# Expert weights and padding loaded four experts at a time, in all pairs of blocks

## The chip, the cores and the metric

One NeuronCore of a Trainium2 chip runs the whole program. The metric is the device time of one execution in microseconds. Five engines run side by side: PE (TensorE), DVE (VectorE), ACT (ScalarE), POOL (GpSimd) and SP (SyncE, which here only issues transfers). They meet at semaphores. Sixteen DMA engines serve the transfers of all of them.

## What is computed

The reference is a transformer block on 64 sequences of 64 tokens, width 256: cross-attention to a latent context, then a mixture of 64 experts, eight for each token, with a shared expert.

```python
x = x + _L0_xattn_ref(_layernorm(x, axis=-1), ctx_512, Wq, Wkv_expand, Wout)
x = x + _L0_ffn_ref(_layernorm(x, axis=-1), router_w, gate_up_proj, down_proj, ...)

# in _L0_ffn_ref, h is (T, 256), T = 64 for a sequence
probs = jax.nn.softmax(jnp.dot(h, router_w.T), axis=-1)
top_vals, top_idx = lax.top_k(probs, 8)
comb = jnp.zeros((T, 64)).at[jnp.arange(T)[:, None], top_idx].add(top_vals / top_vals.sum(-1, keepdims=True))
for each expert e:
    g, u = jnp.split(jnp.dot(h, wgu[e].T), 2, axis=-1)
    acc = acc + jnp.dot(jax.nn.silu(g) * u, wd[e].T) * comb[:, e]
```

The experts' weights are 64 x 128 x 256 (gate and up) and 64 x 256 x 64 (down), in float32: 12 MB.

## The kernel before

The 4096 tokens are 32 blocks of 128 (two sequences). The program has three phases.

In the **routing phase** each block passes through a software pipeline of three steps: attention (steps i to i-2), second normalisation and router (i-2, i-3), and scattering of its rows to a buffer `dispatch` in DRAM, sorted by expert (i-3). `steps` runs it as a loop of two blocks an iteration on each engine; each engine's order within a step is written out by hand, and waits on semaphores join them. The pieces that matter here:

- VectorE's `normalise_2` (L1034) writes the normalised rows of block i-2 into one of two buffers `h2x` (tile `H`); ahead of it, it waits on `dispatched[s]`, that is for the scatters of the block two before, which read the same buffer. `weigh` (L988) writes the choice weights beside them.
- TensorE's `transpose_h2` (L491) transposes the rows for the router; `times_v` (L468), `shared_and_router` (L498), the next block's `project_k`, `transpose_xh`, `transpose_attn`, `project_q` (L402 to L420: L402, L395, L475, L420) and `project_v` (L411) follow, and `prefix` (L512, L513) counts the places in each expert's region. VectorE's `place` (L1026) turns them into row numbers.
- PoolE's `scatter_rows` (L854) issues eight indirect DMAs a block, each of 128 rows of 258 values.
- SyncE loads X two blocks ahead (L303) and the context of a block (L309), the latter after `v_made`, the projection of v two blocks before. Behind every second context load, it issues the loads of expert weights into `WGU` and `WD`, which stay in the on-chip memory for the whole program, and of the padding: rows with weight 0 and no destination that fill the gaps between the experts' regions (32 of them) and nine tiles for spilt rows. All these loads share SyncE's queue.

The **expert phase** takes 160 pairs of 128-row tiles from `dispatch`, runs two experts' matmuls on them and scatters the weighted results. Its matmuls wait for all experts' weights (`experts_in`), and its loads of rows for all padding (`pads_in`). The **last phase** reads eight results for each token, sums them and adds X.

Of the kernel before, what the change touches and what calls it, by code (L numbers as in the profile page):

```python
# [24 lines left out]
P = 128  # L25
# [7 lines left out]
NB = TOKENS // P  # L33
E, I, TOPK = 64, 64, 8
# [27 lines left out]
def build(nc, x, ctxT, wq, wk, wv, wo, w8, sd, wgu, wd, consts, out):  # L62
# [5 lines left out]
    with ExitStack() as es:  # L68
        def sb(name, shape, dt=F32):
            return es.enter_context(nc.sbuf_tensor(name, shape, dt))  # L70

        def sem(name):
            return es.enter_context(nc.semaphore(name))
# [5 lines left out]
        WGU = sb("WGU", [P, E, KC, 2 * I])  # L79
        WD = sb("WD", [P, E, D])  # L80
# [45 lines left out]
        def cut(n):  # L126
# [30 lines left out]
        padding = sb("padding", [P, ROW])  # L157
# [42 lines left out]
        experts_in = sem("experts_in")  # L200
# [23 lines left out]
        padding_ready, pads_in, may_spill, spill_step, windows_step, windows_ready = (  # L224
            sem(n) for n in "padding_ready pads_in may_spill spill_step windows_step windows_ready".split())
# [34 lines left out]
        def early(i, n):  # L260

            return isinstance(i, int) and i < n

        def there(i):

            return not isinstance(i, int) or 0 <= i < NB
# [12 lines left out]
        def pair_there(m):  # L279
            return not isinstance(m, int) or 0 <= m < PAIRS  # L280

        def block_count(i, s):

            return (i - s) * 8 + 16
# [10 lines left out]
        @block.sync  # L295
        def _(sp):
            sp.dma_start(stage[:, 0:C_WIDTH], consts).then_inc(consts_in, 16)

            def load_x(i, s):
                if there(i):  # L300
                    if not early(i, 2):
                        sp.wait_ge(x_in[s], block_count(i, s) - 16)
                    sp.dma_start(X[:, i, :], xf.rearrange("(n p) d -> n p d", p=P)[i]).then_inc(x_in[s], 16)  # L303

            def load_context(i, s):
                if there(i):
                    if not early(i, 2):
                        sp.wait_ge(v_made, i - 1)
                    sp.dma_start(CTX[:, s, :], ctxT[i]).then_inc(ctx_in[s], 16)  # L309

            def load(i, s):
                load_x(i + 2, s)
                load_context(i, s)

            load_x(0, 0)
            load_x(1, 1)
            load_context(0, 0)
            sp.dma_start(WK, wk).then_inc(weights_in, 16)
            sp.dma_start(WV, wv).then_inc(weights_in, 16)
            sp.dma_start(WQ[:, :, :], wq).then_inc(weights_in, 16)  # L320
            load_x(2, 0)
            sp.dma_start(WO[:, :, :], wo).then_inc(weights_in, 16)
            sp.dma_start(WE[:, :, :], w8).then_inc(weights_in, 16)
            sp.dma_start(SD, sd).then_inc(weights_in, 16)
            load_x(3, 1)
            load_context(1, 1)
            EPB = E // 8
            pairs_of = dispatch[0:E // 2 * PAIR_ROWS, :].rearrange("(g r) c -> g r c", r=PAIR_ROWS)
            sp.wait_ge(padding_ready, 2)
            for k in range(SPILLS + 1):  # L330
                sp.dma_start(dispatch[SPILL + (k - 1) * P:SPILL + k * P, :], padding[:, :]).then_inc(pads_in, 16)
            with sp.Fori(2, 2 + 16 - (2 - 1), 2) as i:
                load(i, 0)
                load(i + 1, 1)
                e = sp.snap((i - 2) * (EPB // 2))
                sp.dma_start(WGU[:, bass.ds(e, EPB), :, :], wgu[:, bass.ds(e, EPB), :, :]).then_inc(experts_in, 16)
                sp.dma_start(WD[0:I, bass.ds(e, EPB), :], wd[:, bass.ds(e, EPB), :]).then_inc(experts_in, 16)
                for k in range(4):
                    g = sp.snap((i - 2) * 2 + k)
                    sp.dma_start(pairs_of[g, 0:P, :], padding[:, :]).then_inc(pads_in, 16)  # L340
            with sp.Fori(18, NB - 2 - (2 - 1), 2) as i:
                load(i, 0)
                load(i + 1, 1)
            load_context(NB - 2, 0)
            load_context(NB - 1, 1)

            rows_of = [sp.alloc_register(f"rows{t}") for t in range(2)]

            def load_pair(m, s):
                if not early(m, NP):  # L350
                    sp.wait_ge(xT_made, m - (NP - 1))
                    sp.wait_ge(tags_ready, m - (NP - 1))
                sp.reg_load(rows_of, rtab[0:1, bass.ds(m * 2, 2)])
                for t in range(2):
                    r = sp.snap(rows_of[t], min_val=0, max_val=SPILL + (SPILLS - 1) * P)
                    sp.dma_start(xt[:, s, t, :], dispatch[bass.ds(r, P), :]).then_inc(xt_in[s], 16)

            sp.wait_ge(pads_in, 16 * (GAPS + SPILLS))
            for s in range(2):
                sp.wait_ge(dispatched[s], NB // 2 * 16 * TOPK)  # L360
            sp.wait_ge(rows_made, 2)
            sp.wait_ge(tab_ready, 1)
            for s in range(NP):
                load_pair(s, s)
            with sp.Fori(NP, FULL // 2 - (NP - 1), NP) as m:
                for s in range(NP):
                    load_pair(m + s, s)
            sp.wait_ge(windows_ready, 2)
            with sp.Fori(FULL // 2, PAIRS - (NP - 1), NP) as m:
                for s in range(NP):  # L370
                    load_pair(m + s, s)

            res_of = results.rearrange("(n p k) d -> n p k d", p=P, k=TOPK)
            for s in range(NP):
                sp.wait_ge(scattered[s], 32 * (PAIRS // NP))
            sp.wait_ge(gu_made, PAIRS)
            for s in range(NS):
                sp.dma_start(res[:, s, :, :], res_of[s]).then_inc(res_in[s], 16)
            with sp.Fori(NS, NB - (NS - 1), NS) as i:
                for s in range(NS):  # L380
                    sp.wait_ge(out_ready, i + (s + 1 - NS))
                    sp.dma_start(res[:, s, :, :], res_of[i + s]).then_inc(res_in[s], 16)
# [3 lines left out]
        def _(pe):  # L386
# [170 lines left out]
            pe.matmul(ps[0:1, 4, 0:FULL], columns[:, 1:2], within, start=True, stop=True).then_inc(rows_made, 1)  # L557
            pe.matmul(ps[0:1, 5, 0:FULL], columns[:, 3:4], within, start=True, stop=True).then_inc(rows_made, 1)

            pe.wait_ge(experts_in, 16 * 16)  # L560
            pe.wait_ge(tab_ready, 2)
            pe.wait_ge(windows_ready, 2)

# [4 lines left out]
            def load_experts(m, u):  # L568

                if pair_there(m) and u % 2 == 0:  # L570
                    pe.reg_load(experts[u // 2 % 2], etab[0:1, bass.ds(m * 2, 4)])
# [638 lines left out]
```

## Time and profile before

| | us |
|---|---|
| median of three timed runs | 1072.55 (1068.61 to 1074.66) |
| the profiled execution | 1066.07 |
| its span in the trace | 1064.2 |
| TensorE busy in it | 907.7 (85%) |
| PoolE busy | 586.5 (55%) |
| VectorE, ScalarE busy | 535.7 each (50%) |

The trace is of one execution; its times are from the start of its span. The busy shares are means over the three phases (routing to about 510 us, experts to about 970 us, the last phase behind it), and the change lies in the first. A granted clock of 1.00 is 2.4 GHz on TensorE, 0.50 is 1.2 GHz.

### The profile page before, as it was taken

How to read it: one execution, taken by the hardware profiler on the slowest of the kernel's cores; microseconds unless marked ns; L12 is line 12 of the kernel's file. 1: busy time of each engine (PE TensorE's matmuls, PEld its weight loads, DVE VectorE, ACT ScalarE, POOL GpSimd, SP SyncE). 2: the span in 40 equal slices, each digit the busy share in tenths (PEclk: the TensorE clock that was granted, in tenths of full speed). 3: DMA queues.
4: the chain of work that ended last, by engine and by line, in shares of the span. 5: the costliest groups of instructions: out<-in, count | busy, mean ns of one | idle time of the engine just before them, and what ended most of it. 6: DMA issues, size and time to landing. Idle time of an engine off the chain costs nothing.

```text
span 1064.2 us, 26541 instructions
## 1 busy us (share of the span) xinstructions
PE 907.7 (85%) x6957; PEld 714.0 (67%) x6958; DVE 535.7 (50%) x2076; ACT 535.7 (50%) x1474; POOL 586.5 (55%) x678
## 2 busy tenths in 40 slices
PE   5877887769798888874699999999999999993776
PEld 4755665557577676662577777777777777773564
DVE  2645554556467778756344344444344444332555
ACT  3745654556478878752255555555555555550000
POOL 0156444654367777766377777677777777771000
PEclk8978866787689999985799999999999999996989
DMA  4355424552323322222466666666666435647997
GB/s 130 104 161 166 124 81 142 165 151 90 111 92 102 113 102 92 99 76 85 145 194 192 189 193 191 185 198 191 188 195 188 120 99 186 190 149 294 421 421 313
DMA packets 98652, 176.38 MB, mean 166 GB/s; under 512 B 18496, under 2 KB 75200, under 8 KB 92992
## 3 DMA queue, kind: packets, MB, share of 16 engines
q1 hardware_dynamic: 66368, 100.48, 30.2%
q0 software_dynamic: 27648, 71.36, 19.4%
q10 hardware_dynamic: 4608, 4.20, 1.1%
q8 instruction: 14, 0.23, 0.1%
q14 instruction: 14, 0.11, 0.0%
HBM read 95.03 MB, written 85.37 MB: 170 GB/s over the span
## 4 chain that ended last, share of the span: by engine, by line
PE 57%; DMA 14%; POOL 13%; issue 8%; DVE 6%; SPq 1%; POOLq 0%; ACT 0%; DVEq 0%; ACTq 0%
PE ps L615 16%; PE ps L595 14%; POOL dispatch L854 12%; PE ps L583 9%; DMA WGU<-results 7%; DMA dispatch<-H,small 7%; PE ps L468 3%; PE ps L606 3%; PE ps L402 2%; PE ps L420 2%; DVE junk L1026 2%; PE ps L498 2%; PE ps L633 2%; PE ps L411 1%; PE ps L395 1%
## 5 line engine op out<-in xcount | busy, mean ns | idle before, releaser
L873 POOL DMA_INDIRECT results<-H,small x320 | 315.3, 985 | 140.4 <-issue 120.2
L854 POOL DMA_INDIRECT dispatch<-H,small x256 | 249.9, 976 | 113.8 <-issue 71.0
L1101 DVE COPY PT<-ps 128x512 f32<-128x512 f32 x160 | 110.6, 691 | 207.5 <-PE ps L583 207.4
L811 ACT ACTIVATE H<-ps,small 128x256 f32<-128x256 f32 x320 | 134.3, 471 | 113.1 <-PE ps L615 113.1
L615 PE MATMUL ps<-WD,SM 64*128 x640 | 180.3, 402 | 0.0
L595 PE MATMUL ps<-WGU,PT 128*128 x1280 | 169.9, 276 | 0.0
L595 PEld LDWEIGHTS ps<-WGU,PT 128*128 128x128 f32 x1280 | 156.4, 193 | 0.3 <-issue 0.3
L615 PEld LDWEIGHTS ps<-WD,SM 64*128 64x128 f32 x640 | 106.9, 186 | 40.9 <-issue 31.6
L583 PE MATMUL ps<-ident,wide 128*128 128x128 f32 x640 | 105.9, 288 | 11.6 <-DMA wide<-dispatch 11.6
L583 PEld LDWEIGHTS ps<-ident,wide 128*128 128x128 f32 x640 | 68.0, 142 | 64.6 <-issue 63.7
L792 ACT ACTIVATE SM<-ps 128x128 f32<-128x128 f32 x160 | 44.4, 278 | 122.0 <-PE ps L595 121.3
L633 PE MATMUL ps<-WGU,ident 128*128 128x256 f32 x256 | 67.0, 421 | 36.8 <-DMA WGU<-results 36.6
L633 PEld LDWEIGHTS ps<-WGU,ident 128*128 128x128 f32 x256 | 52.9, 211 | 50.9 <-issue 34.5
L1123 DVE TENSOR_TENSOR SM<-SM,ps 128x128 f32<-128x128 f32 x160 | 46.0, 288 | 61.3 <-ACT SM L792 56.0
L468 PEld LDWEIGHTS ps<-wide,PT 128*64 128x64 f32 x1024 | 66.3, 159 | 6.7 <-issue 6.7
L468 PE MATMUL ps<-wide,PT 128*64 128x34 f32 x1024 | 70.2, 244 | 0.0
L491 PE MATMUL ps<-ident,H 128*128 128x128 f32 x64 | 16.2, 340 | 62.5 <-DVE H L1034 62.3
L848 POOL CAST small<-small 128x8 int32<-128x8 f32 x32 | 6.4, 199 | 112.7 <-DVE junk L1026 111.1
L606 PE MATMUL ps<-ident,SM 128*64 128x128 f32 x320 | 61.1, 273 | 0.0
L483 PE MATMUL ps<-WO,attnT 128*128 128x256 f32 x128 | 43.6, 472 | 17.7 <-ACT attnT L690 17.7
L799 ACT COPY SM<-ps 64x256 f32<-64x256 f32 x160 | 58.6, 366 | 0.0
L1026 DVE SCALAR_TENSOR_TENSOR junk<-expertno,small 128x64 bf16<-128x64 f32 x256 | 55.7, 281 | 1.1
(160 smaller groups left out, 1357.7 us busy)
## 6 DMA issues: line engine op xcount, KB each, us to landing
wide<-dispatch SPq DMA_DIRECT2D x320, 129.0 KB
WGU<-results SPq DMA_DIRECT2D x32, 1024.0 KB, 17.2
WGU<-in_wgu_dram SPq DMA_DIRECT2D x8, 1024.0 KB, 5.8
dispatch<-padding SPq DMA_DIRECT2D x41, 129.0 KB, 8.2
results<-H,small POOLq DMA_INDIRECT x320
X<-in_x_dram SPq DMA_DIRECT2D x32, 128.0 KB, 2.3
WD<-in_wd_dram SPq DMA_DIRECT2D x8, 512.0 KB, 8.1
dispatch<-H,small POOLq DMA_INDIRECT x256
```

Source lines behind the costliest of these rows:

```text
L468: t = pe.matmul(pv_ps[seq, hp, :], PT[:, t_, seq], VBD[:, b, hp, :], start=True, stop=True)
L583: n = pe.transpose(ps[:, u % 2, (t * KC + c) * P:(t * KC + c + 1) * P], xt[:, u % NP, t, c * P:(c + 1) * P], ident[:, :])
L595: n = pe.matmul(ps[:, 2 + u % 2, t * 2 * I:(t + 1) * 2 * I], xTs[:, u % 2, t, kc, :], WGU[:, e, kc, :], start=(kc == 0), stop=(kc == KC - 1))
L606: n = pe.transpose(ps[0:I, 4 + u % 2, t * P:(t + 1) * P], hid[:, u % 2, t, :], ident[:, :])
L615: n = pe.matmul(ps[:, 6 + u % 2, t * D:(t + 1) * D], hTs[:, u % 2, t, :], WD[0:I, expert(u, t), :], start=True, stop=True)
L633: t = pe.matmul(ps[:, 2 + u // 2 % 2, 0:D], ident[:, :], res[:, u, k, :], start=(k == 0), stop=(k == TOPK - 1))
L799: act.copy(hTs[:, u % 2, :, :], ps[0:I, 4 + u % 2, 0:2 * P].rearrange("p (t r) -> p t r", t=2)).then_inc(hT_ready, 1)
L811: n = act.activation(eo[:, u % NP, t, :], ps[:, 6 + u % 2, t * D:(t + 1) * D], ACT.Copy, scale=row_weight[:, u, t:t + 1])
L854: pool.indirect_dma_start(dispatch, bass.IndirectOffsetOnAxis(posi[:, s, k:k + 1], 0), h2x[:, s, k, :], None).then_inc(dispatched[s], 16)
L873: pool.indirect_dma_start(results, bass.IndirectOffsetOnAxis(result_at[:, u, t:t + 1], 0), eo[:, u % NP, t, :], None, bounds_check=TOKENS ...
L1026: t = dve.scalar_tensor_tensor(junk[:, k, :], expertno[:, :], idxf[:, k:k + 1], pose, ALU.is_equal, ALU.mult, accum_out=posf[:, k:k + 1])
L1101: dve.tensor_copy(xTs[:, u % 2, :, :, :], ps[:, u % 2, :].rearrange("p (t k r) -> p t k r", t=2, k=KC)).then_inc(xT_ready, 1)
```

## The change

Before, SyncE loads the weights of eight experts and four pads in each of eight iterations (blocks 2 to 17), and then has a loop without them. After, one loop of 14 iterations (blocks 2 to 29) loads four experts and two pads in each; the two last loads of four experts, four pads, and the nine pads of the spill tiles (formerly at the very start) follow it. The total is the same. The wait ahead of the expert phase counts 32 transfers in place of 16. The diff:

```diff
--- before.py
+++ after.py
@@ -324,23 +324,29 @@
             sp.dma_start(SD, sd).then_inc(weights_in, 16)
             load_x(3, 1)
             load_context(1, 1)
-            EPB = E // 8
+            EPB = 4
             pairs_of = dispatch[0:E // 2 * PAIR_ROWS, :].rearrange("(g r) c -> g r c", r=PAIR_ROWS)
+
+            def load_experts(e):
+                sp.dma_start(WGU[:, bass.ds(e, EPB), :, :], wgu[:, bass.ds(e, EPB), :, :]).then_inc(experts_in, 16)
+                sp.dma_start(WD[0:I, bass.ds(e, EPB), :], wd[:, bass.ds(e, EPB), :]).then_inc(experts_in, 16)
+
+            def pad_gap(g):
+                sp.dma_start(pairs_of[g, 0:P, :], padding[:, :]).then_inc(pads_in, 16)
+
             sp.wait_ge(padding_ready, 2)
+            with sp.Fori(2, NB - 2 - (2 - 1), 2) as i:
+                load(i, 0)
+                load(i + 1, 1)
+                load_experts(sp.snap((i - 2) * 2))
+                for k in range(2):
+                    pad_gap(sp.snap(i - 2 + k))
+            for e in range((NB - 4) * 2, E, EPB):
+                load_experts(e)
+            for g in range(NB - 4, E // 2):
+                pad_gap(g)
             for k in range(SPILLS + 1):
                 sp.dma_start(dispatch[SPILL + (k - 1) * P:SPILL + k * P, :], padding[:, :]).then_inc(pads_in, 16)
-            with sp.Fori(2, 2 + 16 - (2 - 1), 2) as i:
-                load(i, 0)
-                load(i + 1, 1)
-                e = sp.snap((i - 2) * (EPB // 2))
-                sp.dma_start(WGU[:, bass.ds(e, EPB), :, :], wgu[:, bass.ds(e, EPB), :, :]).then_inc(experts_in, 16)
-                sp.dma_start(WD[0:I, bass.ds(e, EPB), :], wd[:, bass.ds(e, EPB), :]).then_inc(experts_in, 16)
-                for k in range(4):
-                    g = sp.snap((i - 2) * 2 + k)
-                    sp.dma_start(pairs_of[g, 0:P, :], padding[:, :]).then_inc(pads_in, 16)
-            with sp.Fori(18, NB - 2 - (2 - 1), 2) as i:
-                load(i, 0)
-                load(i + 1, 1)
             load_context(NB - 2, 0)
             load_context(NB - 1, 1)
 
@@ -557,7 +563,7 @@
             pe.matmul(ps[0:1, 4, 0:FULL], columns[:, 1:2], within, start=True, stop=True).then_inc(rows_made, 1)
             pe.matmul(ps[0:1, 5, 0:FULL], columns[:, 3:4], within, start=True, stop=True).then_inc(rows_made, 1)
 
-            pe.wait_ge(experts_in, 16 * 16)
+            pe.wait_ge(experts_in, 16 * 2 * (E // 4))
             pe.wait_ge(tab_ready, 2)
             pe.wait_ge(windows_ready, 2)
```

On SyncE, the start of the program before the change, from the last of the first loads to the loop (`dispatch<-padding` are the pads):

```order
L303 DMA X<-in_x_dram 128x256
L309 DMA WD<-in_ctxT_dram 64x128
L331 DMA dispatch<-padding 128x258 x9
L332 UNCONDITIONAL_BRANCH
L332 ISA
L303 ISA
```

After the change, at the same place on SyncE:

```order
L303 DMA X<-in_x_dram 128x256
L309 DMA WD<-in_ctxT_dram 64x128
L338 UNCONDITIONAL_BRANCH
L338 ISA
L303 ISA
```

The nine pads are gone from here. On SyncE, the loop body behind the two context loads, before the change (`WGU` and `WD` are the weights of eight experts):

```order
L336 DMA WGU<-in_wgu_dram 128x2048
L337 REGISTER_ALU
L337 DMA WD<-in_wd_dram 64x2048
L340 ISA
L340 DMA dispatch<-padding 128x258
L340 ISA
L340 DMA dispatch<-padding 128x258
L340 ISA
L340 DMA dispatch<-padding 128x258
L340 ISA
L340 DMA dispatch<-padding 128x258
```

And after it, on SyncE at the same place and on to what stands behind the loop:

```order
L331 DMA WGU<-in_wgu_dram 128x1024
L332 REGISTER_ALU
L332 DMA WD<-in_wd_dram 64x1024
L335 ISA
L335 DMA dispatch<-padding 128x258
L335 ISA
L335 DMA dispatch<-padding 128x258
L338 REGISTER_ALU
L338 COMPARE_AND_BRANCH
```

Each transfer of weights is half as wide, and two pads stand where four stood. Behind the loop, on SyncE, after the change:

```order
L338 COMPARE_AND_BRANCH
L331 DMA WGU<-in_wgu_dram 128x1024
L332 DMA WD<-in_wd_dram 64x1024
L331 DMA WGU<-in_wgu_dram 128x1024
L332 DMA WD<-in_wd_dram 64x1024
L335 DMA dispatch<-padding 128x258 x4
L349 DMA dispatch<-padding 128x258 x9
L309 DMA WD<-in_ctxT_dram 64x128 x2
```

Before the change the loop's end on SyncE led into a second loop of X and context loads alone:

```order
L332 COMPARE_AND_BRANCH
L341 UNCONDITIONAL_BRANCH
L341 ISA
L303 ISA
L303 DMA X<-in_x_dram 128x256
```

Four transfers of weights and 13 pads now stand between the loop and the context loads of blocks 30 and 31, with no wait among them.

## Rows read from the trace of the kernel before

**Rows 1.** The page, part 2: the granted clock of TensorE in 40 slices of the span.

```profile
PEclk8978866787689999985799999999999999996989
```

**Rows 2.** Windows (engines' busy time, then PEclk, DMA share, GB/s) of the routing phase.

```profile
295.84:321.64 25.80, 24.19 (x241) 19.31 (x241) 18.27 (x81) 18.86 (x52) 17.48 (x23) 0.86 0.29 100
321.64:415.50 93.86, 83.18 (x954) 65.39 (x953) 73.92 (x328) 76.45 (x209) 67.33 (x89) 1.00 0.31 103
415.50:439.10 23.60, 21.08 (x242) 16.52 (x240) 18.59 (x83) 19.29 (x54) 16.98 (x23) 1.00 0.27 93
```

**Rows 3.** Timeline of SyncE's issues (start, duration, what).

```profile
52.90 0.51 SPq L309 DMA_DIRECT2D WD<-in_ctxT_dram  x1
...
226.08 0.42 SPq L336 DMA_DIRECT2D WGU<-in_wgu_dram  x1
...
415.52 23.66 SPq L309 DMA_DIRECT2D WD<-in_ctxT_dram  x3
```

**Rows 4.** The page, part 6: DMA issues, KB each, us to landing.

```profile
WGU<-in_wgu_dram SPq DMA_DIRECT2D x8, 1024.0 KB, 5.8
...
dispatch<-padding SPq DMA_DIRECT2D x41, 129.0 KB, 8.2
...
WD<-in_wd_dram SPq DMA_DIRECT2D x8, 512.0 KB, 8.1
```

**Rows 5.** The chain that ended last, 220 to 256 us (start, duration, what).

```profile
220.87 1.07 POOL dispatch L854
...
229.86 9.12 DMA dispatch<-H,small
...
239.55 0.69 PE ps L491 x2
...
251.08 0.05 PE ps L512
...
255.70 1.07 POOL dispatch L854
```

**Rows 6.** Waits: who waited for whom, us in total, times, longest.

```profile
DVE H L1034 <- DMA dispatch<-H,small: 46.7, 10, 6.3
```

**Rows 7.** Timeline of PoolE and VectorE in an unloaded pair.

```profile
384.86 0.96 POOL L854 DMA_INDIRECT dispatch<-H,small  x1 [0.30 <-issue]
...
387.64 0.41 DVE L1034 TENSOR_SCALAR H<-X,small 128x256 f32 x1
```

**Rows 8.** The chain around three other places, and of one scatter alone.

```profile
290.82 0.43 PE ps L491 x2
...
300.69 0.05 PE ps L512
...
329.51 0.43 PE ps L491 x2
...
335.91 0.03 PE ps L512
...
443.76 3.31 DMA dispatch<-H,small
...
447.75 0.44 PE ps L491 x2
...
455.72 0.03 PE ps L512
...
508.01 2.56 DMA dispatch<-H,small
```

**Rows 9.** Windows (columns as in rows 2) around loads and around slow clock.

```profile
226.00:239.00 13.00, 5.92 (x69) 4.46 (x67) 5.15 (x34) 6.42 (x20) 9.41 (x12) 0.85 0.95 260
235.00:252.00 17.00, 12.45 (x71) 10.58 (x72) 6.11 (x23) 6.56 (x17) 6.21 (x8) 0.50 0.36 98
293.00:303.00 10.00, 10.00 (x42) 8.14 (x42) 4.84 (x33) 4.94 (x16) 7.21 (x9) 0.50 0.32 110
450.00:453.00 3.00, 3.00 (x15) 2.23 (x16) 1.57 (x7) 1.02 (x4) 2.08 (x4) 0.51 0.25 89
```

## The prediction

> **What bounds the kernel now.** Start with the page: the odd line is the granted clock of TensorE [rows 1]. It swings between 6 and 9 tenths over the first twelve slices and then holds at 9 for some, though the program repeats the same block 32 times (a slice is 26.6 us). Next read the stretches of the routing phase [rows 2]: two blocks take 23.6 us from 415.5 to 439.1 us, where no expert weights are loaded, at a clock of 1.00. SyncE's own rows give the loading stretch: the loads of experts go out right behind every second context load [rows 3]. From the context load at 52.90 us (block 5, whose pair carries the second load of experts) to the one at 415.52 us (block 29) lie 12 pairs of blocks in 362.6 us; seven of them carry a load, five do not. The change acts on these 12 pairs, and on the pair behind them.
>
> The chain of waits tells why a loading pair is long [rows 5]. PoolE issues a block's eight scatters of rows from 220.87 to 229.86 us; the last takes 9.12 us to land. Only then may VectorE overwrite the buffer they were read from (L1034), and TensorE's transpose of it (L491) comes at 239.55 us. PoolE's first scatter of the next but one block comes at 255.70 us. So one loading pair is 8.99 + 9.12 + 0.57 + 16.15 = 34.8 us: the scatters' issue (220.87 to 229.86), the last one's landing, VectorE's turn (to 239.55), and TensorE's and VectorE's way to the next scatter. VectorE waits for such landings 10 times, 46.7 us in all, 6.3 us at most [rows 6]; the seven loading pairs give one each, three are elsewhere. In the unloaded stretch L1034 starts 2.78 us after the last scatter's issue (387.64 - 384.86) and waits for nothing [rows 7]. A landing later than about 2.8 us is a stall, and it comes straight onto the chain.
>
> The stall has a second price. From 235 to 252 us the granted clock is 0.50, which is 1.2 GHz in place of 2.4 [rows 9]; the fall comes while TensorE sits idle for the landing. From L491 to L512 TensorE needs 11.53 us there (239.55 to 251.08), and 6.40 us in the unloaded stretch (329.51 to 335.91) [rows 5, 8]. So 5.1 us of a loading pair are clock. Take both away, and the pair's formula is 8.99 + D + 0.57 + (16.15 - 5.13) = 20.6 + D, D being the landing time of the last scatter; with D of 2.9 that is 23.5, which agrees with the unloaded 23.6. **The working formula is 20.6 + D + C**, C being the clock's price.
>
> **The change part by part.** (a) A load today is 1024 + 512 KB of weights and 4 x 129 KB of padding, 2052 KB [rows 4]; it becomes 1026 KB, 14 times in place of 8, counting what follows the loop. In the 12 pairs, all 12 now carry a load instead of seven.
>
> What is D then? Nothing in the trace shows a half load, so I bound it. Upper end: the queues moved 260 GB/s over 226 to 239 us [rows 9]; 1026 KB less is 3.9 us less, D = 9.1 - 3.9 = 5.2. Lower end: from the load's issue at 226.08 to the landing at 238.98 us are 12.9 us; a scatter with nothing in its way takes 2.6 (508.01 us, [rows 8]); the remaining 10.3 us halve, so it lands at 233.9 us, D = 4.0. The upper end keeps the scatters' own bytes whole, which I hold true, the lower one lets the queue drain in their favour. I take 4.5: a stall of 1.7 us in place of 6.3.
>
> And C? Three cases of TensorE held up shortly are there [rows 8]. At 290.82 us, behind a loading pair, L491 to L512 takes 9.87 us, 3.5 more than 6.40, and the clock is 0.50 from 293 to 303 [rows 9]. At 447.75 us, after a landing of just 3.31 us, it takes 7.97 us, 1.6 more, with the clock at 0.51 from 450 to 453. The long stall costs 5.1. So even half a microsecond of stall took the clock down once. I take the middle one, 3.5, and keep 1.6 and 5.1 as ends. Each of the 12 pairs: 20.6 + 4.5 + 3.5 = 28.6 us, 343.2 in all, against 362.6 [rows 3]: **-19.4 us**. Halving the load spares 6.2 us per pair in seven pairs, and costs about 5 in the five that had none. That is the trade.
>
> (b) Behind the loop stand two more loads and 13 pads, with no wait between them and the last loop load. Blocks 28 and 29 issue this load at about where 415.52 us is now; the pair there takes 23.6 us today [rows 2]. When its last scatter is issued, about 4 us behind the first load as now (229.86 - 226.08), some of the next loads are ahead of it as well, up to today's 2 MB; so D lies between 5.2, the upper end above, and today's 9.1. I take the middle, 7.2, with the full clock price: 20.6 + 7.2 + 5.1 = 32.9, **+9.3 us**. The pair behind a slow one pays too: 25.8 us from 295.84 to 321.64 in place of 23.6 [rows 2], **+2.2 us**. It stands once inside the 12 pairs today and then behind them. The contexts of blocks 30 and 31 are queued behind all this (SyncE issues them last). The three loads and 13 pads are 4.2 MB, the scatters of two blocks beside them 2.1 MB (16 of 129 KB), together 24 us at 260 GB/s; block 30 projects its context a pair of blocks later, 33 us by the sum above. So this costs nothing; if that cover is gone, it is at most the 13 pads' 6.4 us.
>
> (c) The nine pads in front go away. They are issued behind the weights and the first contexts for which TensorE starts, so I put this at 0; at best it is the 4.5 us that their 1161 KB take at 260 GB/s. The waits for all experts and all pads stand behind the last block's scatters, which still run at 508.01 us [rows 8], some 90 us behind the load at 415.52; 24 us of transfers are hidden there. 0.
>
> Sum: -19.4 + 9.3 + 2.2 = **-7.9 us**. The profiled execution is 1066.07 us (span 1064.2), 6.5 us under the median of 1072.55 of the three timed runs. I apply the difference to the median: 1072.55 - 7.9 = **1065 us**.
>
> One rule on the queues bears on D: the Trainium skill (DMA: Bandwidth & Descriptors, Queues, rings and completion order) says that each DMA engine takes turns between queues, a packet at a time. That speaks for scatters not waiting for the whole of the load; with D at 4.0 in every pair the sum would be 12 x 0.5 = 6 us lower. The measured 9.12 us shows that turns alone don't save them.
>
> **The rivals.** First, *the stall is too short to take the clock down*. For it: the unloaded stretch has small gaps every block and stays at 1.00 [rows 2]. Against it: 447.75 us, and 290.82 us, where no landing was late [rows 8]. Pairs of 20.6 + 4.5 = 25.1 us give 301.2, -61.4; the last pair 27.8, +4.2; sum -57, **1015 us**. The Trainium skill (TensorE: Matmul & The Clock Gate, HAM oscillation) tells of the same fall for longer idle gaps in a wait for DMA, and so would rather have it this way.
>
> Second, the other side: *the small stall brings the whole clock price in every pair*. If TensorE falls back at the start of the transpose, it stays slow to L420 as today. 20.6 + 4.5 + 5.1 = 30.2, 362.4 in 12 pairs, -0.2; with the +11.5 behind them +11.3, **1084 us**. It decides from 29.3 us a pair on ((362.6 - 11.5) / 12): with C at 5.1 a D of 3.6 is enough to lose. For it: the loading pair of rows 5 paid all of it, and a low first quarter in rows 1 says that the others did too. Against it: VectorE waited 6.3 us there, mine is 1.7.
>
> Third, *halving does not shorten the landing*, since scatters stand behind whatever part of the load is there. 20.6 + 9.1 + 5.1 = 34.8 us in every pair: +55, and +13.4 at the end, **1141 us**. Against it: 13 us of queues at 0.95 of their time [rows 9] are bytes, and half of the load's are gone; so I give it little.
>
> **How the numbers follow.** Forecast 0.46, within 1036 (D 4.0, C 1.6: 26.2 a pair, -48.2 + 11.5) and 1092 (D 5.2, C 5.1: 30.9 a pair, +8.2 + 11.5); clock stays 0.18; whole clock price 0.30; landing not shorter 0.06. Half a per cent, 5.4 us, is about what a measurement tells from no change. Faster: 0.28 of the forecast (it is on the edge of the bound) and 0.18. Same: 0.13 and 0.03 of the second rival. Slower: 0.05, 0.27 and 0.06. Range 1028 to 1092: it leaves out the inner part of the first rival, the third, and the far end.
>
> **What would show it.** L1034's waits for the scatters: about 16 instead of 10 (12 pairs, the one of the last loads, three elsewhere), 1.7 us each, and 4 to 6 near the last loads. Last scatters of a loading pair landing in 4 to 5 us. Pairs of context loads 28.6 us apart. The clock at 0.50 for 3 to 10 us in each pair from 60 us to the end of loading. Wrong would be: no wait at L1034 (D under 2.9), or L491 to L512 at 6.4 us in most pairs (first rival), or at 11.5 in all (second).

## The result

The changed kernel takes 1071.03 us (median of 20 runs, 1064.66 to 1076.19), the kernel before 1067.35 us (20 runs, 1058.08 to 1074.66; the three runs ahead of the prediction had 1072.55). The ratio is 1.0041, with a 95% interval of 1.0021 to 1.0061: by the ratio the change costs 4.4 us (2.2 to 6.5), where 7.9 us of gain were forecast.

The page of the changed kernel, its span, the first engine's busy time and the granted clock in 40 slices (compare [rows 1]):

```profile
span 1066.8 us, 26572 instructions
...
PE 931.9 (87%) x6957; PEld 734.2 (69%) x6958; DVE 536.6 (50%) x2076; ACT 535.4 (50%) x1474; POOL 585.7 (55%) x678
...
PEclk8988788887778778885799999999999999996898
```

The clock's dips are now shallower, and go on to the eighteenth slice; the 5 and 7 behind it stand in both kernels. Next, windows of the changed kernel with the columns of [rows 2]: from the context load of block 5 to that of block 29, and the pair behind it. The starts are in the second fence, SyncE's timeline.

```profile
53.35:408.87 355.52, 312.00 (x2858) 248.93 (x2856) 223.71 (x985) 229.79 (x625) 203.67 (x266) 0.79 0.38 119
408.87:441.30 32.43, 26.47 (x239) 21.10 (x239) 18.24 (x81) 18.86 (x51) 15.63 (x22) 0.78 0.76 196
```

```profile
53.35 0.51 SPq L309 DMA_DIRECT2D WD<-in_ctxT_dram  x1
...
408.87 0.51 SPq L309 DMA_DIRECT2D WD<-in_ctxT_dram  x1
...
412.08 0.36 SPq L331 DMA_DIRECT2D WGU<-in_wgu_dram  x1
...
416.45 7.63 SPq L349 DMA_DIRECT2D dispatch<-padding  x9
427.61 14.20 SPq L309 DMA_DIRECT2D WD<-in_ctxT_dram  x2
```

The 12 pairs take 355.5 us in place of 362.6, so 29.6 us each, where 28.6 were forecast. The next pair takes 32.4 us (forecast 32.9). Next are the waits of VectorE for the scatters (total, times, longest; compare [rows 6]), and the chain through one pair (compare [rows 5]):

```profile
DVE H L1040 <- DMA dispatch<-H,small: 27.8, 14, 3.8
```

```profile
164.01 1.07 POOL dispatch L860
...
172.97 4.47 DMA dispatch<-H,small
...
177.46 0.42 DVE H L1040
...
178.00 0.69 PE ps L497 x2
178.69 3.16 PE ps L474 x32
...
189.53 0.05 PE ps L518
...
194.17 1.07 POOL dispatch L860
```

The last scatter lands in 4.47 us in place of 9.12; VectorE's wait is 1.57 us here, in place of 6.26. But from the transpose (L497, which was L491) to the prefix (L518, was L512) TensorE still takes 11.53 us (178.00 to 189.53), exactly as in [rows 5], with its matmuls at 1.2 GHz. A window of that stretch shows the granted clock of 0.50:

```profile
179.00:190.00 11.00, 11.00 (x67) 9.54 (x67) 4.17 (x17) 5.85 (x16) 5.59 (x8) 0.50 0.26 87
```

The routing phase as a whole: the last scatter of all is issued at 508.34 us, against 508.01 [rows 8]. The pieces are +0.4 (start) - 7.1 (12 pairs) + 9.3 (the pair behind them, 32.4 against 23.2 between 415.52 and 438.68) - 2.3 (the rest), 0.3 us in all. The traced span is 2.6 us longer, and 2.3 of these lie behind the routing phase, where nothing was changed; one execution of each can't split the 4.4 us further.

### The profile page after: what moved, and what is told of

Read it like the earlier page. It is cut to its first block, busy times and chain, and to the rows that moved or that the text cites. A ratio compares the mean times of both kernels' runs of the same rounds, so it can differ in the third digit from the quotient of the medians.

```text
span 1066.8 us, 26572 instructions
## 1 busy us (share of the span) xinstructions
PE 931.9 (87%) x6957; PEld 734.2 (69%) x6958; DVE 536.6 (50%) x2076; ACT 535.4 (50%) x1474; POOL 585.7 (55%) x678
## 4 chain that ended last, share of the span: by engine, by line
PE 61%; DMA 14%; POOL 10%; issue 7%; DVE 6%; SPq 1%; POOLq 0%; DVEq 0%; ACT 0%; ACTq 0%
PE ps L621 16%; PE ps L601 14%; POOL dispatch L860 10%; PE ps L589 9%; DMA WGU<-results 7%; DMA dispatch<-H,small 6%; PE ps L474 4%; PE ps L612 3%; PE ps L426 3%; PE ps L408 3%; DVE junk L1032 2%; PE ps L504 2%; PE ps L417 1%; PE ps L639 1%; PE ps L401 1%
## 5 line engine op out<-in xcount | busy, mean ns | idle before, releaser
L474 PEld LDWEIGHTS ps<-wide,PT 128*64 128x64 f32 x1024 | 70.0, 167 | 6.4 <-issue 6.4
L474 PE MATMUL ps<-wide,PT 128*64 128x34 f32 x1024 | 74.0, 251 | 0.0
L854 POOL CAST small<-small 128x8 int32<-128x8 f32 x32 | 6.3, 196 | 107.7 <-DVE junk L1032 106.6
L497 PE MATMUL ps<-ident,H 128*128 128x128 f32 x64 | 15.7, 332 | 44.5 <-DVE H L1040 44.1
```

Source lines behind the costliest of these rows:

```text
L474: t = pe.matmul(pv_ps[seq, hp, :], PT[:, t_, seq], VBD[:, b, hp, :], start=True, stop=True)
```

## The experiments

Two questions were open: is it the granted clock that eats the gain in landing, or do the bytes themselves take their time; and does a load cost the same wherever it is put?

### TensorE kept busy through the wait (e_fill)

```diff
+ pe.wait_ge(pt_ready, ...)
+ if s == 0:
+     for _ in range(16):
+         pe.matmul(ps[:, 7, 0:2 * P], identb[:, :], causalb[:, :], start=True, stop=True)
  pe.wait_ge(h2_ready, i + 1)
- pe.wait_ge(pt_ready, ...)
```

The wait on `pt_ready` moves ahead of the one on `h2_ready`, the matmuls stand between them, in even steps alone. (This diff and the following ones are shortened.)

> The changed kernel with 16 bf16 matmuls of 256 columns on TensorE ahead of its wait for the normalised rows, in even steps alone, into a part of PSUM that the transposes then overwrite. Theory A (a stall of 1.2 to 2.9 us costs mostly through the granted clock, 3.5 to 5 us a pair): the clock stays at 1.00 in the loading stretch, the waits of VectorE for scatters stay (1 to 3 us each), pairs take 25 to 26.5 us in place of 29.6, the kernel is 35 to 50 us faster than the changed one, so 0.955 to 0.97 of the kernel before. Theory B (the time is the transfers' own; the slow clock only goes along with it): pairs stay near 29.6 us or grow by the matmuls' 1.7 us, the kernel is 0 to 20 us slower than the changed one.

Measured: 1027.14 us, ratio 0.9644 (0.9592 to 0.9696), 44 us faster than the changed kernel. Its windows (first the loading stretch, then 11 us right behind a wait of 1.91 us, as the window of the changed kernel above lies behind one of 1.57):

```profile
52.00:370.00 318.00, 282.70 (x3106) 223.26 (x3104) 228.94 (x1017) 235.42 (x640) 208.31 (x271) 0.98 0.44 136
166.58:177.58 11.00, 10.24 (x119) 8.18 (x119) 8.71 (x39) 8.55 (x22) 6.43 (x9) 1.00 0.30 99
```

VectorE's timeline, first and last wait for scatters of the 12 pairs:

```profile
64.91 0.41 DVE L1043 TENSOR_SCALAR H<-X,small 128x256 f32<-128x256 f32 x1 [3.44 <-DMA dispatch<-H,small]
```

```profile
349.02 0.41 DVE L1043 TENSOR_SCALAR H<-X,small 128x256 f32 x1 [2.22 <-DMA dispatch<-H,small]
```

At this last wait the matmuls run from 346.66 to 348.58 us. The clock is 0.98 over the stretch (0.80 in the changed kernel), though the waits are no shorter: 1.6 to 3.4 us in all 12 pairs. Behind one of the 12 (2.22 us, at 242.75) the clock fell even so, and TensorE's way to the prefix took 9.69 us. Eleven pairs lie between the two rows: 25.8 us each. Theory A holds; a pair costs 29.6 - 25.8 = 3.8 us more when TensorE idles through its stall.

### The same on the kernel before (b_fill)

```diff
# the loop of the routing phase, split so that only its first part has the matmuls
- with eng.Fori(5, NB - 3 - (2 - 1), 2) as i:
+ with eng.Fori(5, 17 - (2 - 1), 2) as i:      # 56 matmuls of 256 columns in even steps
+ with eng.Fori(17, NB - 3 - (2 - 1), 2) as i: # none
```

> The kernel before with 56 bf16 matmuls of 256 columns (about 6 us) on TensorE ahead of its wait for the normalised rows, only in the seven even steps whose wait is the long one behind a load, and none afterwards. Theory A (the granted clock is a price of its own beside the stall): loading pairs take 29 to 31 us in place of 34.8, the kernel is 25 to 40 us faster (0.963 to 0.977), and the changed kernel with its 16 matmuls (0.964) is level with it or up to 15 us faster: the gain in landing that the change brings is real, and is seen once the clock is taken out. Theory B (the change brings no gain in landing worth the name): this kernel is clearly faster than the changed one with matmuls, by 10 us or more (under 0.955).

Measured: 1031.39 us, ratio 0.9675 (0.9617 to 0.9732), level with e_fill's 0.9644; the medians are 4.3 us apart. L1034 (here L1042) comes at 66.63 us and, six loading pairs on, at 241.63: 29.2 us a pair, with waits of 5.3 to 6.1 us. In the kernel before the same six pairs go from 66.26 to 273.48 us, 34.5 each. So 5.4 us a pair were the clock's in the kernel before, which paid them seven times; the changed kernel pays about 4 twelve times.

### The load behind the scatters (b_phase, a_phase)

```diff
  with sp.Fori(4, ..., 2) as i:
      load(i, 0)
      load(i + 1, 1)
+     sp.wait_ge(place_ready, i - 2)
      # the load of experts and pads
```

`place_ready` counts PoolE's first instruction behind each block's scatters (L854 in a_phase). Blocks 2 and 3 and their load stand ahead of the loop, without the wait.

> The kernel before, with one wait more: SyncE issues each load of eight experts and four pads only when PoolE has issued the eight scatters of the block that is under way (about 5 us later than now). Theory A (what costs is that the load is put in front of the last scatter of a block): with 11.75 us until the next block's last scatter, most of the 2 MB is gone by then; the last scatters land in 2.5 to 5 us, loading pairs take 24 to 29 us in place of 34.8, the kernel is 40 to 80 us faster, 0.93 to 0.96. Theory B (what costs is the bytes, whenever they come): pairs stay at 33 to 36 us, ratio 0.99 to 1.01.

> The changed kernel with the same wait: each load of four experts and two pads goes out when PoolE has issued the scatters of the block under way. Theory A (place of the load): no last scatter has the load in front of it, all land in under 3.5 us, no stall and no fall of the clock up to block 28; pairs of 23.5 to 24.5 us, only the load behind the loop costs 5 to 13 us; 0.93 to 0.95 of the kernel before. Theory B (bytes): pairs stay at about 29.6 us, ratio 1.00.

Measured: b_phase 1013.77 us, 0.9513 (0.9463 to 0.9563); a_phase 1004.57 us, 0.9420 (0.9370 to 0.9470). In a_phase, the timelines of SyncE and PoolE around one load, and the windows from 61 to 226 us, with six loads in them:

```profile
154.50 0.35 SPq L331 DMA_DIRECT2D WGU<-in_wgu_dram  x1
...
155.72 0.97 SPq L335 DMA_DIRECT2D dispatch<-padding  x2
...
171.96 0.51 SPq L309 DMA_DIRECT2D WD<-in_ctxT_dram  x1
```

```profile
153.14 0.96 POOL L866 DMA_INDIRECT dispatch<-H,small  x1 [0.30 <-issue]
154.10 0.21 POOL L854 COPY H<-places 128x8 int32<-128x8 int32 x1
...
164.88 0.96 POOL L866 DMA_INDIRECT dispatch<-H,small  x1 [0.30 <-issue]
...
176.61 0.96 POOL L866 DMA_INDIRECT dispatch<-H,small  x1 [0.30 <-issue]
```

```profile
61.00:226.00 165.00, 145.54 (x1682) 114.43 (x1666) 129.76 (x573) 133.73 (x365) 116.97 (x151) 1.00 0.48 148
```

The load goes out at 154.50 us, behind the last scatter at 153.14, and has 10 us until the next block's last one, at 164.88. L1046 shows no wait from 85 to 215 us and its starts are 23.4 to 23.6 us a pair apart; the clock is 1.00. So in these pairs neither the bytes nor the number of loads cost anything; their place ahead of a last scatter does. What a_phase still pays is the bunch behind the loop: VectorE waits 4.72 us (366.33), and the context load queued behind the bunch takes 13.23 us to land, so that TensorE needs 13.51 us from the transpose to the prefix. With 2 MB at once (b_phase) two waits at the first scatters (1.1 and 1.8 us) and three later ones of 1.6 to 2.3 us are left. All but the one of 1.1 us stand ahead of a step at the slow clock.

### The bunch behind the loop undone (a_tail)

```diff
+ for k in range(SPILLS + 1):            # ahead of the loop again
+     sp.dma_start(dispatch[...], padding[:, :])
  ...
  load_context(NB - 2, 0)
  load_context(NB - 1, 1)
+ for e in range((NB - 4) * 2, E, EPB):  # the last two loads and four pads: behind the contexts
+     load_experts(e)
```

> The changed kernel with its end undone: the nine pads for spilt rows are again at the start, and the last two loads of four experts with their four pads go out behind the context loads of blocks 30 and 31. If the bunch behind the loop costs what the prediction gave it (9.3 us for its pair), that pair falls from 32.4 us to the 29.6 of the others, and the kernel is 3 to 6 us faster than the changed one, about 0.999 of the kernel before. If the last load merely moves its stall to the next pair, there is no difference to the changed kernel (1.004).

Measured: 1086.24 us, 1.0185 (1.0132 to 1.0238), 15 us *slower* than the changed kernel; both forecasts missed. The chain (start, duration, what):

```profile
410.78 5.11 DMA dispatch<-H,small
...
441.57 8.81 DMA dispatch<-H,small
451.64 3.16 PE ps L474 x32
...
514.80 2.44 DMA dispatch<-H,small
```

The loop's last load (issued at 407.03) costs its pair a landing of 5.11 us, and the two loads behind it, now in front of the scatters of a later block, cost a second stall: 8.81 us to land, a wait of 7.32, and the slow clock behind it (L474 takes 3.16 us). The last scatter of all is 6.5 us later than in the changed kernel (514.80 against 508.34). In the bunch, three loads share one stall. The other 9 us of the median are not explained by this trace, whose execution (1074.94) is the fastest of this kernel.

### The pads alone (a_pads)

```diff
+ load_experts(0)
+ for g in range(E // 2):   # all 32 pads of the gaps with the first load
+     pad_gap(g)
  # the later iterations load weights only
```

> The changed kernel with all 32 pads of the gaps put into the first iteration (before the first scatters), so that each later load is 768 KB of weights alone in place of 1026 KB. Theory A: the last scatter lands sooner, in 3.3 to 4 us in place of 4.1 to 5.4, VectorE waits 0.3 to 1.2 us; a stall that short pays the clock only in some pairs: pairs of 25 to 28.5 us, 15 to 45 us faster than the changed kernel (0.96 to 0.99 of before). If the clock falls at any stall at all: pairs of 28.5 to 29 us, 5 to 12 us faster than the changed one (0.993 to 0.999).

Measured: 1019.73 us (1008.91 to 1031.34), 0.9586 (0.9529 to 0.9642), 51 us faster than the changed kernel, more than expected. The profiled execution is the fastest. VectorE at one wait, and the windows around it:

```profile
183.99 0.41 DVE L1041 TENSOR_SCALAR H<-X,small 128x256 f32 x1 [0.32 <-DMA dispatch<-H,small]
```

```profile
172.00:186.00 14.00, 11.87 (x144) 9.49 (x144) 11.05 (x44) 11.42 (x32) 10.25 (x13) 1.00 0.49 153
```

PoolE issued the last scatter at 180.76, 3.2 us before L1041 starts; in the changed kernel it is 4.5. A quarter of the load's bytes, in rows of 1032 bytes, were two thirds of what it kept the scatters waiting beyond the 2.6 us of [rows 8]. But for one, the waits of this trace in the loading stretch are 0.16 to 0.42 us, and behind none of these did the clock fall; behind the one of 1.43 us (232.70) it did, and L498 to L519 took 9.96 us. Why the pads weigh more than their bytes is not shown: their rows are short, and they write to DRAM as the scatters do, and no run varied one without the other. The Trainium skill (DMA: Bandwidth & Descriptors, Queues, rings and completion order) has the engines take turns between queues, a packet at a time. The result is not against it, but no run here varied the row length alone.

### Everything put where no scatter is behind it (best, best_fill)

```diff
+ load(2, 0); load(3, 1)
+ for e in range(0, 12, EPB): load_experts(e)
+ for g in range(6): pad_gap(g)
+ # the nine pads for spilt rows
+ with sp.Fori(4, NB - 2 - (2 - 1), 2) as i:
+     load(i, 0); load(i + 1, 1)
+     sp.wait_ge(place_ready, i - 2)
+     load_experts(sp.snap(i * 2 + 4))   # and two pads; nothing behind the loop
```

> The changed kernel with its loads put where no scatter is behind them: twelve experts, six pads and the nine pads for spilt rows at blocks 2 and 3, ahead of the first scatters; the other 52 experts and 26 pads in fours and twos in 13 iterations, each issued when PoolE has issued the scatters of the block under way; nothing behind the loop. If a stall needs a load in front of a last scatter, there is none but at the first scatters (one block, up to 3 us) and in the last pair; pairs take 23.5 us throughout, and the kernel is 10 to 20 us faster than the one with the wait alone (0.942): 0.925 to 0.935. If the loads cost something wherever they are, it stays at 0.94.

> The same with 8 bf16 matmuls of 256 columns ahead of the wait for the normalised rows in all even steps. If short idle times still take the clock down here and there, they cost less: 0 to 8 us faster than without. If the clock is whole anyway, the matmuls' 0.9 us in 16 steps are a loss of 0 to 12 us.

Measured: best 991.47 us, 0.9328 (0.9263 to 0.9392); best_fill 991.38 us, 0.9307 (0.9251 to 0.9363), no difference between them. The forecasts hold. The windows of best over six pairs, and PoolE's timeline around its one stall:

```profile
85.00:225.00 140.00, 123.92 (x1396) 97.66 (x1396) 110.45 (x490) 113.92 (x310) 99.69 (x128) 1.00 0.46 147
```

```profile
214.27 1.07 POOL L863 DMA_INDIRECT dispatch<-H,small  x1 [0.93 <-POOL small L857]
217.47 0.97 POOL L863 DMA_INDIRECT dispatch<-H,small  x1 [2.13 <-issue]
...
225.11 0.96 POOL L863 DMA_INDIRECT dispatch<-H,small  x1 [0.30 <-issue]
```

PoolE sat 2.13 us between two scatters with nothing that the profile shows, where 0.30 is usual. The last scatter came that much late, VectorE waited 1.86 us (227.82), and L500 to L521 took 10.14 us. In best_fill the same pause brings a wait of 1.49 us and no fall of the clock: 6.25 us. The pause is no chance event. It stands in all twelve traces ahead of the same scatter, the 114th of the routing phase, and again ahead of the 226th (2.07 to 2.13 us; once, in b_phase, 3.18). In the changed kernel it is this row:

```profile
256.85 0.97 POOL L860 DMA_INDIRECT dispatch<-H,small  x1 [2.13 <-issue]
```

What makes it is open. Best is 13 us faster than a_phase (1004.57 us), which still pays for the bunch behind its loop.

### How the price counts (seven_halves, no_wait)

```diff
- sp.wait_ge(place_ready, i - 2)   # of best: in all 13 iterations (no_wait)
- sp.wait_ge(place_ready, i - 2)   # of best: in the first seven (seven_halves)
```

> The fully re-placed kernel (twelve experts at blocks 2 and 3, the others in fours behind the scatters, 0.933) with the wait on PoolE's scatters taken out of its first seven later loads alone, those of blocks 4 to 17; the six loads behind them keep it. If each half load in front of a last scatter costs its own 6 us (29.6 against 23.5), this costs 7 x 6 = 42 us: 1028 to 1038 us, 0.965 to 0.975. If the price is that of the bytes of all loads together, or grows with the number of pairs that are slow one behind another, it lies elsewhere: under 20 us or over 60.

> The fully re-placed kernel with the wait taken out of all 13 later loads: the place in the queue is that of the changed kernel, and only the start (twelve experts ahead of the first scatters) and the missing bunch behind the loop are kept. If the wait is what gains, this is 13 x 6 = 78 us slower than with it, 1060 to 1072 us, level with the kernel before (0.995 to 1.007). If the start and the end carried the gain, it stays at 1000 to 1030 us.

Measured: seven_halves 1035.08 us, 0.9677 (0.9600 to 0.9753); no_wait 1065.30 us, 0.9978 (0.9950 to 1.0005). Against best that is 44 us for seven loads and 74 for 13: 6.2 and 5.7 us each, or 5.3 each by the ratios, which set each batch against its own runs of the kernel before. So the price is about one per load ahead of a last scatter and adds up in a straight line, within some 8 us of noise on the seven. The traces have a stall in 6 of the 7 pairs and in 11 of the 13. The start and the end that best has beside the wait gain little without it (no_wait is 5.7 us faster than the changed kernel).

## Why the prediction was wrong

**Right: the chain and its formula.** 20.6 + D + C describes the pairs. In the 12 pairs ten have a stall.

**Right: the landing.** D was forecast at 4.5, within 4.0 and 5.2; the chain has 4.1 to 4.8 in nine of the ten, 5.4 in the last. The waits add up to 19.5 us, 1.6 a pair (forecast 1.7), of which 1.8 us are PoolE's pause at 256.85, which the sum did not have.

**The step that failed: C, "I take the middle one, 3.5".** From L497 to L518 TensorE took 9.3 to 11.3 us behind each of the ten waits (by the starts of the first instructions), against 6.25 without, and 9.5 and 9.7 in two steps behind. In all 12 pairs that is 52.4 us, or 4.4 a pair. The 0.9 us a pair that are missing make 11 us, and the forecast with it would be +3 us instead of -7.9.

The choice rested on three cases of different kinds. At 290.82 us [rows 8] there was no wait for a scatter at all, only a slow step before. At 447.75 us the prediction read "half a microsecond of stall" from the landing of 3.31 us, but VectorE's row has a wait of 2.00 us, as it came earlier in that step:

```profile
447.17 0.52 DVE L1034 TENSOR_SCALAR H<-X,small 128x256 f32<-128x256 f32 x1 [2.00 <-DMA dispatch<-H,small]
```

So 1.6 us was the price of a wait of 2.0, at the end of the routing phase, where TensorE's steps differ from those of the loop; it says little of waits in the loop. There a stall of 1.25 to 2.9 us brought some 90% of the long one's price on average, as the second rival (0.30) had it. Only its 30.2 us a pair was a bit too much, as two pairs had no stall: behind a slow step VectorE comes later anyway. Why the end is milder is open. In best a wait of 1.92 us there left the clock whole (L500 to L521 6.25 us):

```profile
373.03 0.60 DVE L1043 TENSOR_SCALAR H<-X,small 128x256 f32<-128x256 f32 x1 [1.92 <-DMA dispatch<-H,small]
```

**The end.** Its pair had a D of 8.27 for the forecast 7.2, and still 32.4 us for 32.9. The 2.2 us behind it did not come: TensorE went through the next step at 6.24 us, and the stretch to the last scatter was 2.3 us shorter than before. These errors went the other way, so that the routing phase of the traced execution is only 0.3 us longer. C thus takes the forecast gain away, but how the measured loss of 4.4 us comes about beyond that is not shown.

**The rivals.** The first, clock whole at a short stall, was wrong for the waits of 1.25 us and more in the loading stretch, and right in a_pads for 0.16 to 0.42 us. The Trainium skill (TensorE: Matmul & The Clock Gate, HAM oscillation) tells of the fall for longer idle gaps than most of these; the trace of the changed kernel has it behind waits of 1.25 to 2.9 us too. The third, landing not shorter, was wrong.

**Not asked.** The bigger miss is one of view. I priced the size of a load and the number of loads, and took its place, behind a context load and in front of the last scatters, as given. [rows 3] and [rows 5] had it: the load goes out at 226.08 us, the last scatter at 229.86. In a_phase it goes out behind the last scatter and costs its pair nothing.

## What to carry to other kernels

A bulk load's size mattered less here than which small, waited-for transfer was issued behind it: issue the load just behind that transfer, with a semaphore that is already there. Halving a stall halves only the wait; the clock's part of the price was paid nearly in full for each stall, so many short stalls can cost as much as few long ones. Read a stall's length from the wait of the engine that stalls, not from the landing time. To see which part it is, fill the idle time of TensorE with matmuls that nothing reads: the waits stay and the clock's part goes.

## What the runs showed of the hardware

- In the loading stretch of the changed kernel ten waits of VectorE of 1.25 to 2.9 us, with TensorE idle for them, were each followed by a slow step (9.3 to 11.3 us in place of 6.25; a granted clock of 0.50 from 179 to 190 us at one of them). Waits of 0.16 to 0.42 us in a_pads and one of 1.10 us in b_phase (61.85) were not, and neither was one of 1.92 us in best at the end of the routing phase (373.03). So no one length of the wait divides the cases.
- 16 matmuls of 256 columns ahead of the wait (1.92 us at 346.66, with a wait of 2.22 behind it) kept the clock at 0.98 over the stretch, and made the kernel with 12 stalls 44 us faster though they do nothing.
- Taking 258 KB of pads in rows of 1032 bytes out of a load of 1026 KB brought the landing of the last scatter 1.3 us forward.
- PoolE pauses for about 2.1 us ahead of its 114th and its 226th scatter in all twelve traces (ahead of 217.47 us in best), which was enough for a stall of 1.86 us and a fall of the clock.
